# A graph network kernel: the second graph's statistics of x ahead of the last projection's bias

**Profiler page.** The page is one execution under the profiler, slowest core; times in us unless marked ns, Lnnn a source line. Parts: engine busy times, 40 slices in busy tenths (PEclk is TensorE's granted clock), DMA queues, the critical chain, the costliest instruction groups (busy, mean ns, idle before and its releaser), DMA issues. The chain is left out here.

```text
span 1778.0 us, 37680 instructions
## 1 busy us (share of the span) xinstructions
PE 1744.1 (98%) x11840; PEld 1716.7 (97%) x11840; DVE 1441.5 (81%) x3939; ACT 1034.7 (58%) x2190; POOL 733.1 (41%) x927
## 2 busy tenths in 40 slices
PE   7999999999999999999899999999999999999996
PEld 7999999999999999999799999999999999999996
DVE  6888888888888888888778787778887888787876
ACT  5565555565555566555555656655566556656564
POOL 4655565655566555566722221122212122211222
PEclk9999999999999999999899999999999999999998
DMA  5110111111111111112111111111011110111110
GB/s 200 53 49 29 59 50 56 41 58 30 59 50 56 41 47 41 57 49 85 66 55 60 40 37 41 59 59 59 18 41 59 59 59 18 59 42 59 59 34 20
DMA packets 73400, 93.96 MB, mean 53 GB/s; under 512 B 4641, under 2 KB 71713, under 8 KB 73377
## 3 DMA queue, kind: packets, MB, share of 16 engines
q1 hardware_dynamic: 73376, 93.68, 16.6%
HBM read 68.49 MB, written 25.17 MB: 53 GB/s over the span
## 5 line engine op out<-in xcount | busy, mean ns | idle before, releaser
L1178 POOL TENSOR_TENSOR n_c_sigma<-n_c_var,n_half 128x2 f32<-128x2 f32 x64 | 44.5, 695 | 581.2 <-DVE n_c_var L1283 581.2
L528 POOL TENSOR_TENSOR n_proj_lo<-n_proj,n_proj_hi 128x384 fp32r<-128x384 f32 x256 | 260.4, 1019 | 56.1 <-ACT n_proj_hi L453 55.9
L67 PE MATMUL n_ps_w<-n_w_hi,hT_halves 128*128 128x384 f32 x1152 | 272.2, 344 | 1.1 <-ACT n_ident_r L513 1.1
L72 PE MATMUL n_ps_w<-n_w_hi,hT_halves 128*128 128x384 f32 x1152 | 263.5, 336 | 0.0
L77 PE MATMUL n_ps_w<-n_w_lo,hT_halves 128*128 128x384 f32 x1152 | 262.9, 335 | 0.0
L453 ACT ACTIVATE n_proj_hi<-n_proj 128x384 fp32r<-128x384 f32 x256 | 133.0, 520 | 167.3 <-DVE n_proj L709 166.2
L72 PEld LDWEIGHTS n_ps_w<-n_w_hi,hT_halves 128*128 128x128 f32 x1152 | 206.6, 188 | 0.0
L77 PEld LDWEIGHTS n_ps_w<-n_w_lo,hT_halves 128*128 128x128 f32 x1152 | 206.3, 188 | 0.0
L709 DVE TENSOR_TENSOR n_proj<-n_ps_w,row 128x384 f32<-128x384 f32 x256 | 142.0, 555 | 69.4 <-PE n_ps_w L77 63.1
L67 PEld LDWEIGHTS n_ps_w<-n_w_hi,hT_halves 128*128 128x128 f32 x1152 | 195.2, 190 | 1.4 <-ACT n_ident_r L513 1.4
L1114 ACT ACTIVATE n_wh_hi<-n_ps_wh 128x512 fp32r<-128x512 f32 x192 | 113.4, 590 | 92.9 <-PE n_ps_wh L998 90.7
(11 more groups left out here) (146 smaller groups left out, 4832.6 us busy)
## 6 DMA issues: line engine op xcount, KB each, us to landing
x_in<-x SPq DMA_DIRECT2D x64, 384.0 KB, 4.2
x_res<-x SPq DMA_DIRECT2D x64, 384.0 KB, 3.6
x<-x_out SPq DMA_DIRECT2D x32, 384.0 KB, 2.8
out<-x_out SPq DMA_DIRECT2D x32, 384.0 KB, 2.8
adj_in<-adj SPq DMA_DIRECT2D x64, 128.0 KB, 3.7
n_w_raw<-weights SPq DMA_DIRECT2D x9, 576.0 KB, 6.4
row<-rows SPq DMA_DIRECT2D x12, 192.0 KB, 8.6
w_raw<-weights SPq DMA_DIRECT2D x3, 576.0 KB, 9.0
```

Of the source, the lines that this page charges most:

```text
L67: pe.matmul(out, a_hi, b_hi, start=(i == 0), stop=False)
L72: pe.matmul(out, a_lo, b_hi, start=False, stop=False)
L528: pool.tensor_tensor(proj_lo[:, b, m], proj[:, b, m], proj_hi[:, b, m].bitcast(F32), ALU.subtract).then_inc(proj_lo_ready, 1)
```

**Old kernel.**

| | before |
|---|---|
| time, median of 3 runs (lowest to highest) | 1779.81 us (1779.34 to 1780.74) |
| the profiled execution: its own time, its span | 1779.77 us, 1778.0 us |
| TensorE matmuls busy | 1744.1 us, 98% |
| DVE busy | 1441.5 us, 81% |
| ScalarE busy | 1034.7 us, 58% |
| GpSimd busy | 733.1 us, 41% |
| TensorE clock granted, mean | 0.994 of full speed |
| DMA, mean over the span | 53 GB/s |

**Computes.**

```python
h = jnp.maximum(_layernorm(x, axis=-1), 0.0)
# two layers of network one:
    u = jnp.einsum('bid,bjd->bij', h, h) / temper
    a = jax.nn.softmax(u, axis=-1)
    delta = a * adjacency_matrix
    attn = delta / (jnp.sum(delta, axis=-1, keepdims=True) + 1e-10)
    hl = h @ wl.T + b_l
    hs = h @ ws.T + b_s
    hr = h @ wr.T + b_r
    ctx = (jnp.einsum('bij,bjd->bid', attn * upper, hl) + diag_a[..., None] * hs
           + jnp.einsum('bij,bjd->bid', attn * lower, hr))
    h = jax.nn.relu(layernorm(ctx) * g + beta)
x = x + h
# network two: layernorm and relu again, two layers with other scores, x = x + its result
```

**Patch.** In the branch that handles a next step of the second layer (k + 1 is 2 or 3, so k is 1 or 2), the statistics of the second graph's x are taken ahead of the bias of projection 5 and not behind it. The condition on k goes, as it always holds in this branch. Nothing else is changed.

```diff
                 if (k + 1) % STEPS < STREAMS:
                     hT_low(it, k + 1)
                     proj_bias(it, k, 5)
                 else:
+                    x_stats_of(it, k + 1, 1)
                     proj_bias(it, k, 5)
-                    if k in (1, 2):
-                        x_stats_of(it, k + 1, 1)
                     hT_low(it, k + 1)
                 context_sum(it, k, 0)
```

**Estimate beforehand.** Network one was taken as bound by TensorE, its matmuls back to back. Regaining 0.19 us in each of 32 steps, 6.1 us, takes 1779.8 to 1773.7 us, within 1771.5 and 1777.0; network two only starts earlier.

**Outcome.** New time over old: 0.9957, so close to no change.

The changed kernel takes 1772.08 us (median of 6 runs, 1771.63 to 1773.11) against 1779.78 us for the kernel before (6 runs, 1779.34 to 1780.74): 7.7 us less. The ratio is 0.9957, 95% interval 0.9944 to 0.997.

What follows compares the result with a forecast made beforehand.

Steps and rivals of the forecast that it cites:

- DVE matters only where it hands TensorE an operand late, and the scores wait for `hT_low`: Network one, steps k = 1 and 2: scores' first matmul starts 0.15 us after `hT_low` ends; TensorE loses 0.19 us per step.
- The statistics fit into the idle time ahead of the last bias, and the bias does not move: DVE, steps k = 1 and 2: statistics of 0.55 us fit into 0.68 us idle ahead of the last bias, which stays put.
- The gain does not need the idle time to be filled, only an earlier `hT_low`: Steps k = 1 and 2, implied: `hT_low` starting 0.46 us earlier, ending near 417.79, removes the scores' wait.
- 0.3 us or so to spare: Steps k = 1 and 2: `hT_low` would end near 417.79, scores want it at 418.28, leaving about 0.3 us of slack.
- 32 × 0.19 us = 6.1 us, so 1773.7 us: Two steps in each of 16 iterations regain 0.19 us each on TensorE, from 1779.8 to 1773.7 us, 0.34% faster.
- If only the wait comes back, 3.8 us: Smaller-gain case: only the scores' wait of 0.12 us returns in each of 32 steps, 3.8 us, giving 1776.0 us.
- The other side: Statistics overrun DVE's gap, delaying last bias, `hT_low` and next projections about 0.1 us every step; near 1783 us; slower by over 0.2%: 0.03.

**Why the prediction was right, and what it missed.**

The main cause is shown. In steps k = 1 and 2 of network one TensorE waited for the low half of the next layer's operand (`hT_low`), which DVE finished late because the statistics of x stood ahead of it. The change moves them into DVE's idle time ahead of the last bias, and 0.22 us of TensorE's time comes back in each of 32 steps, 7.0 us of the 7.7 us measured (1779.78 to 1772.08 us). With `hT_low` held back by 0.47 us again, in the order of the change, the kernel took 1779.97 us; held back by 0.92 us it took 1793.92 us. With the statistics put behind `hT_low`, which leaves the other work of DVE late and `hT_low` early, it took 1773.59 us. The forecast was 1773.7 us within 1771.5 and 1777.0; the mechanism is the one that was forecast, and the measured time lies near the lower end, as the loss per step was reckoned too small.

- *DVE matters only where it hands TensorE an operand late, and the scores wait for `hT_low`.* Right. The scores followed the last context products by 0.47 us and now follow by 0.35 us, and the delays reproduce the wait.
- *The statistics fit into the idle time ahead of the last bias, and the bias does not move.* Right: 0.68 us of idle time became 0.21 us, and the bias waits for its projection as before.
- *The gain does not need the idle time to be filled, only an earlier `hT_low`* was implied and holds for most of it: with the statistics behind `hT_low`, the idle time unused, the kernel took 1773.59 us. Of the 1.5 us between that and 1772.08 us, 1.0 us lie in network one, where the late context sums leave the transposes less room; that they are the cause is read from the trace and not shown.
- *0.3 us or so to spare.* Too much. It was reckoned to the scores' first matmul; but what the wait for `hT_low` holds is the weight load, which runs 0.17 us ahead of that matmul when nothing holds it up. This load reads only the high half, which had long been written; it waits because the program's wait stands ahead of both. In the changed kernel the load starts 0.31 us after `hT_low` ends, and in the waiting kernels it follows by 0.12 us, so about 0.19 us are spare. A delay of 0.16 us cost nothing that the runs show (1772.83 us, whose runs overlap with those of 1772.08, and in network one the same time to 0.01 us), and one of 0.47 us cost everything.
- *32 × 0.19 us = 6.1 us, so 1773.7 us.* The forecast took 0.19 us as the loss of a step, and this is the term that was mis-sized. It was read from the last context products to the start of the next projection, where the matmuls are not yet back at their pace: that projection took 1.594 us instead of 1.567. Read to the next transposes, the loss is 0.12 + 0.10 = 0.22 us, and 32 of them make 7.0 us. The remaining 0.7 us are not explained: 0.5 of them lie behind network one in the two traces, where nothing was changed and where the profiled executions of the six kernels differ by up to 1.0 us.
- *If only the wait comes back, 3.8 us.* Did not happen: the slower matmuls behind the wait (0.783 us from the scores to the next projection) went with it (0.713 us). This part of the price did not grow with the wait: it was 0.786 us after a wait of 0.58 us. The 0.03 us in the projection behind were not fixed; after the wait of 0.58 us they were absent.
- *The other side, that the statistics do not fit in the idle time and hold the bias back, as DVE is slowed or x comes late, about 1783 us.* Did not happen: the statistics took 0.54 us at their new place, and they waited for no load there.

The Trainium skill, in "TensorE: Matmul & The Clock Gate", section "Step-by-step: what each phase is for", says that TensorE pulls a weight load ahead of matmuls in flight. This case's traces agree: the load for the scores ran 0.17 us ahead of its matmul where `hT_low` was early, and 0.03 us ahead where it was late and the load waited.

The matmuls' busy time in network one fell from 850.07 to 842.88 us with no matmul taken away, while the weight loads stayed at 839.26 and 839.77 us, which is 97.4% and 98.3% of the two stretches. The Trainium skill, in "Perfetto Trace Analysis", section "Identifying the Most-Contended Engine", advises to judge TensorE by the arithmetic that it does against its peak and by the busy share of its weight loads, and not by that of its matmuls; the trace agrees for the weight loads, as the 7.1 us lost here were hidden in the matmuls' busy time and show as idle time of the weight loads.

**What to carry to other kernels.**

On an engine that looks fully busy, compare the same sequence in two steps of the loop from start to start: 0.19 us between two otherwise equal steps gave away a wait that the list of the matmuls' waits did not have. Look at the weight loads too: their list had it, as 7.5 us in 30 waits of one line, with no engine named. Measure such a loss up to a point where the pace is the same again. Count the slack of an operand to the first instruction that the wait holds, which here was the weight load, though it did not read the late half; whether the load could go ahead with the wait on the matmul alone, and what that would be worth, no run tried. On the feeding engine, put work that nobody waits for soon into idle time that is bound to another event, and not between a released wait and the operand that the bounding engine needs next.

**What the runs showed of the hardware.**

A stop of TensorE for 0.12 us cost 0.10 us beyond the wait itself, 0.07 us in the six matmuls behind it and about 0.03 us in the next projection. After a wait of 0.58 us the first part was 0.07 us again and the second was absent; why is not known. The weight load began 0.12 us after the end of the DVE instruction that released it, in every step that waited, and it did so though it reads only the half that had long been written. The granted clock was 1.00 throughout network one in the kernels before and after, which is the 2.4 GHz level, so it has no part in the difference.
